# Stores of y in halves, earlier loads of x, a place of its own for the scaled x, and one shift for two batches

### What does this kernel compute?

```python
v = groupnorm(x, 32 groups)                  # per batch and group
q = einsum('bhwc,dc->bhwd', v, Wq) + bq
attn = softmax(einsum('bnc,kc->bnk', q, Mk), over the tokens n)
attn = attn / (1e-9 + attn.sum over k)
out = einsum('bnk,ck->bnc', attn, Mv) + bv
mean, var = out.mean(axis=(0, 1)), out.var(axis=(0, 1))    # over all batches and tokens
out = (out - mean) * rsqrt(var + 1e-5) * gamma + beta + v
y = x + where(out > 0, out, 0.2 * out)
```

### What does the change do?

Each tile of y is stored by two DMAs, one for each half of a partition's row (4 KB), each as soon as its half is ready. Loads of x for tiles 12 to 15 are issued one step after the store of their slot rather than four; the later ones stay at four. The scaled x gets a tile of its own in place of `stage` slot 1; attention slots 14 to 21 lie in `stage` slots 1 and 2, and GpSimd scales tiles 0 and 1 ahead of the norm's guess; the spread of the first scale moves into pass 1. The shift of the logits is computed for two batches by one set of matmuls. Wq is loaded after tile 7 of x rather than ahead of tile 2.

```diff
@@ -30,11 +30,14 @@
 ATTN_SLOTS = 3
 X_SLOTS = 12
 
-A2_MAIN = 18
-A2_SLOTS = A2_MAIN + 4
+A2_MAIN = 14
+A2_SLOTS = A2_MAIN + 8
 HL_SLOTS = 4
 EARLY = 6
 X2_AHEAD = 8
+
+X2_FIRST = 11
+FIRST_LOADS = 4
 GROUP = 1
 
 LATE_ATTN = 11
@@ -144,10 +147,10 @@
 
         r_bc = sb("r_bc", [P, 2, CC])
         T_bc = sb("T_bc", [P, 2, CC])
+        xr = sb("xr", [P, 2, 4, CC])
 
         xs = stage[:, :, :].rearrange("p s (j c) -> p s j c", j=4)
         zs = stage[:, 0, :].rearrange("p (s c n) -> p s c n", s=2, c=CM)
-        xr = stage[:, 1, :].rearrange("p (s t c) -> p s t c", s=2, t=4)
 
         attn_late = stage[:, :, :].rearrange("p s n -> p (s n)")[:, 0:LATE_ATTN * 4 * (K + 1)]\
             .rearrange("p (n t k) -> p n t k", n=LATE_ATTN, t=4)
@@ -166,7 +169,7 @@
         var_p = ps[:, 6, 3 * K:3 * K + CH]
         misc = ps[:, 7, :]
         gmean_p, gvar_p, dev_p, sq_p = (misc[:, 8 * i:8 * i + CH] for i in range(4))
-        lshift_p = misc[:, 32:33]
+        lshift_p = misc[:, 32:34]
         mean_p = misc[:, 40:40 + CH]
 
 
@@ -313,13 +316,13 @@
 
             return (attn_ready, n + 1) if late(n) is None else (attn_ready_act, late(n) + 1)
 
-        def T_p(b):
+        def spread_p(b):
 
             return misc[:, CC:2 * CC] if b == 0 else aux_b[:, CC:2 * CC]
 
         def attn2_slot(n):
             q = n % A2_SLOTS
-            return attn2[:, q, :] if q < A2_MAIN else stage[:, 2, (q - A2_MAIN) * 4 * K:(q - A2_MAIN + 1) * 4 * K]
+            return attn2[:, q, :] if q < A2_MAIN else stage[:, 1 + (q - A2_MAIN) // 4, (q - A2_MAIN) % 4 * 4 * K:((q - A2_MAIN) % 4 + 1) * 4 * K]
 
         def loads(sem_list, n):
 
@@ -335,8 +338,6 @@
                 sp.dma_start(vecs[CH * n:CH * n + CH, :], v.rearrange("(c p) -> c p", p=P)).then_inc(vecs_loaded, 16)
             sp.dma_start(MvS0, Mv.rearrange("(c p) k -> p c k", p=P)).then_inc(mv_loaded, 16)
             for i in range(1, STAGE):
-                if i == 2:
-                    sp.dma_start(WqS, Wq.rearrange("(d p) c -> p d c", p=P)).then_inc(wq_loaded, 16)
                 sp.dma_start(stage[:, i, :], x_st[i]).then_inc(x_loaded[i], 16)
 
             for s in range(STEPS):
@@ -359,6 +360,9 @@
                 if n < NS:
                     sp.wait_ge(xt_ready, 2 * (n - STAGE + 1))
                     sp.dma_start(stage[:, n % STAGE, :], x_st[n]).then_inc(x_loaded[n % STAGE], 16)
+                if n == SB - 1:
+
+                    sp.dma_start(WqS, Wq.rearrange("(d p) c -> p d c", p=P)).then_inc(wq_loaded, 16)
                 n = tile_at(s, LAG_LOGITS)
                 if n is not None and n >= NS - X_SLOTS:
                     sp.wait_ge(logits_ready, n + 1)
@@ -378,15 +382,15 @@
 
             for g in range(0, NS, GROUP):
 
-                for i in range(g, g + GROUP):
-                    q = i % X_SLOTS
-                    for h in range(2):
-                        sp.wait_ge(y_ready[h], i + 1)
-                    sp.dma_start(y_st[i], ring[:, q, :]).then_inc(y_stored[q], 16)
-                for n in range(g + X2_AHEAD, g + X2_AHEAD + GROUP):
-                    if X_SLOTS <= n < NS:
+                q = g % X_SLOTS
+                for h in range(2):
+                    sp.wait_ge(y_ready[h], g + 1)
+                    sp.dma_start(y_st[g][:, 2 * h * C:2 * (h + 1) * C], ring[:, q, 2 * h * C:2 * (h + 1) * C]).then_inc(y_stored[q], 16)
+                for n in (g + X2_FIRST, g + X2_AHEAD):
+                    early = X_SLOTS <= n < X_SLOTS + FIRST_LOADS
+                    if early and n == g + X2_FIRST or X_SLOTS + FIRST_LOADS <= n < NS and n == g + X2_AHEAD:
                         q = n % X_SLOTS
-                        sp.wait_ge(y_stored[q], 16 * (n // X_SLOTS))
+                        sp.wait_ge(y_stored[q], 32 * (n // X_SLOTS))
                         sp.dma_start(ring[:, q, :], x_st[n]).then_inc(x2_loaded[q], 16)
                 for n in range(g + A2_SLOTS, g + A2_SLOTS + GROUP):
                     if n < NS:
@@ -394,7 +398,7 @@
                         sp.wait_ge(attnT_ready, n - A2_SLOTS + 1)
                         sp.dma_start(attn2_slot(n), attn_dram[n]).then_inc(attn2_loaded[q], 16)
             for q in range(X_SLOTS):
-                sp.wait_ge(y_stored[q], 16 * ((NS - q + X_SLOTS - 1) // X_SLOTS))
+                sp.wait_ge(y_stored[q], 32 * ((NS - q + X_SLOTS - 1) // X_SLOTS))
 
         @block.gpsimd
         def _(pool):
@@ -488,10 +492,8 @@
                 pool.tensor_tensor(xr[:, i % 2, :, :], xr[:, i % 2, :, :],
                                    T_bc[:, b % 2, :].unsqueeze(1).to_broadcast([P, 4, CC]), ALU.add).then_inc(xr_ready, 1)
 
-
-            pool.wait_ge(late_spilled, 16 * LATE_ATTN)
-            pool.wait_ge(gram_done, NS)
             scale_x(0)
+            scale_x(1)
             pool.wait_ge(var_b_ready, 1)
             pool.tensor_tensor(guess[:, :], var_b[:, :], half_neg[:, :], ALU.pow).then_inc(bn_guess, 1)
 
@@ -499,7 +501,6 @@
             pool.wait_ge(bn_s_ready, 1)
             pool.tensor_tensor(MvT2[:, :, :], MvC[:, CM:CH, :], bn_s[:, CM:CH].unsqueeze(2).to_broadcast([P, CM, K]),
                                ALU.mult).then_inc(MvT2_ready, 1)
-            scale_x(1)
             add_constant(0)
             add_constant(1)
             for i in range(2, NS):
@@ -539,8 +540,9 @@
             for s in range(STEPS):
                 if s == 3:
                     setup1()
-                if 5 <= s < 5 + CH:
-                    setup2(s - 5)
+                if SB <= s < SB + 2:
+                    setup2(2 * (s - SB))
+                    setup2(2 * (s - SB) + 1)
                 if s == 10:
                     pe.wait_ge(setup_sbuf, 5)
 
@@ -558,15 +560,16 @@
                 b = batch_at(s, 1)
                 if b is not None:
                     pe.wait_ge(chan_ready, b + 1)
-                    if b >= 1:
-                        pe.wait_ge(lbias_ready, b)
+                    if b >= 2:
+                        pe.wait_ge(lbias_ready, b // 2)
                     pe.matmul(gmean_p, gavg[:, :], chan[:, :, 0], start=True, stop=True).then_inc(gmean_ready, 1)
 
                 b = batch_at(s, 3)
-                if b is not None:
+                if b is not None and b % 2:
+
                     pe.wait_ge(shift_ready, b + 1)
                     for c in range(CH):
-                        mm = pe.matmul(lshift_p, AT[:, c, :], shift[:, b, c:c + 1], start=(c == 0), stop=(c == CH - 1))
+                        mm = pe.matmul(lshift_p, AT[:, c, :], shift[:, b - 1:b + 1, c], start=(c == 0), stop=(c == CH - 1))
                     mm.then_inc(lshift_ready, 1)
 
                 n = tile_at(s, LAG_LOGITS)
@@ -598,6 +601,15 @@
                     pe.wait_ge(spread_ready, b + 1)
                     pe.matmul(gvar_p, gavg[:, :], spread[:, :], start=True, stop=True).then_inc(gvar_ready, 1)
 
+                if s == NS + LAG_LOGITS:
+
+                    pe.wait_ge(rstd_ready, B)
+                    pe.wait_ge(lbias_ready, B // 2)
+                    for c in range(CM):
+                        mm = pe.transpose(spread_p(0)[:, c * P:(c + 1) * P], rstd[:, 0, CM + c:CM + c + 1].to_broadcast([P, P]),
+                                          ident[:, :])
+                    mm.then_inc(r_psum, 1)
+
                 n = tile_at(s, LAG_TURN)
                 if n is not None:
                     pe.wait_ge(probs_ready, n + 1)
@@ -640,7 +652,7 @@
                 pe.wait_ge(MvS_ready, b + 1)
 
                 if b == 0:
-                    pe.wait_ge(r_bc_ready, 1)
+                    pe.wait_ge(*attn_done(NS - 1))
                 else:
                     pe.wait_ge(T_bc_ready, b)
                 for c in range(CM):
@@ -649,13 +661,9 @@
 
             def spread_scale(b):
 
-                if b == 0:
-                    pe.wait_ge(rstd_ready, B)
-                    pe.wait_ge(*attn_done(NS - 1))
-                else:
-                    pe.wait_ge(Wc_lo_ready, b + 1)
+                pe.wait_ge(Wc_lo_ready, b + 1)
                 for c in range(CM):
-                    mm = pe.transpose(aux_b[:, CC + c * P:CC + (c + 1) * P], rstd[:, b, CM + c:CM + c + 1].to_broadcast([P, P]),
+                    mm = pe.transpose(spread_p(b)[:, c * P:(c + 1) * P], rstd[:, b, CM + c:CM + c + 1].to_broadcast([P, P]),
                                       ident[:, :])
                 mm.then_inc(r_psum, 1)
 
@@ -665,7 +673,7 @@
                     pe.wait_ge(bn_self, 8)
                 pe.wait_ge(r_bc_ready, b + 1)
                 for c in range(CM):
-                    mm = pe.transpose(T_p(b)[:, c * P:(c + 1) * P], Tcol[:, b, CM + c:CM + c + 1].to_broadcast([P, P]),
+                    mm = pe.transpose(spread_p(b)[:, c * P:(c + 1) * P], Tcol[:, b, CM + c:CM + c + 1].to_broadcast([P, P]),
                                       ident[:, :])
                 mm.then_inc(T_psum, 1)
 
@@ -725,7 +733,6 @@
 
 
 
-            spread_scale(0)
             turn_attn(0)
```

(22 more changed lines are left out.)

### What does the profiler show before the change?

How to read it: one execution, slowest core, us unless ns; L and a number is a source line. 1 busy time by engine, 2 the same in 40 slices (tenths; PEclk the granted TensorE clock), 3 DMA queues, 4 the chain that set the end, 5 groups by cost and what they waited for, 6 DMA issues and landing times.

```text
span 1520.6 us, 27318 instructions
## 1 busy us (share of the span) xinstructions
PE 1455.3 (96%) x9619; PEld 1233.8 (81%) x9619; DVE 1239.7 (82%) x2276; ACT 1033.5 (68%) x1665; POOL 1275.3 (84%) x726
## 2 busy tenths in 40 slices
PE   6899999999999999999998999999999999999996
PEld 6677777778777787777677999999888888888895
DVE  5678888888888888888776888888888878888785
ACT  4678877888778887788664666666555555555564
POOL 0469999989999899999866999998888888888895
PEclk9999999999999999999999999999999999999998
DMA  9656666666666666665587999999999999999996
GB/s 345 222 208 226 224 216 229 219 225 221 218 231 218 227 216 222 228 219 205 191 286 248 367 423 423 422 422 423 423 423 423 423 423 423 423 423 421 424 424 276
DMA packets 98278, 473.38 MB, mean 311 GB/s; under 512 B 10320, under 2 KB 16992, under 8 KB 48992
## 3 DMA queue, kind: packets, MB, share of 16 engines
q1 hardware_dynamic: 98144, 471.65, 79.6%
HBM read 303.83 MB, written 167.77 MB: 310 GB/s over the span
## 4 chain that ended last, share of the span: by engine, by line
PE 62%; SPq 24%; DMA 7%; DVE 2%; issue 1%; POOL 1%; ACT 1%; POOLq 0%; DVEq 0%; ACTq 0%
PE ps L585 14%; PE ps L554 14%; PE ps L592 12%; SPq L385 9%; SPq L390 8%; SPq L395 6%; DMA out_dram<-ring 5%; PE ps L618 4%; PE ps L610 4%; PE ps L711 2%; PE ps L699 2%; DMA ring<-in_x_dram 1%; PE ps L721 1%; PE ps L723 1%; PE ps L722 1%
## 5 line engine op out<-in xcount | busy, mean ns | idle before, releaser
L480 POOL TENSOR_TENSOR stage<-ring,r_bc 128x1024 f32<-128x1024 f32 x128 | 307.0, 2398 | 84.5 <-DMA ring<-in_x_dram 48.8
L1029 DVE BATCH_NORM_STATS2 bnst<-ring 128x6 f32<-128x512 f32 x512 | 316.2, 680 | 52.9 <-ACT ring L796 52.4
L488 POOL TENSOR_TENSOR stage<-stage,T_bc 128x1024 f32<-128x1024 f32 x128 | 306.5, 2395 | 12.6 <-ACT T_bc L872 1.7
L448 POOL TENSOR_TENSOR x_hl<-ring,x_hl 128x1024 fp32r<-128x1024 f32 x123 | 292.6, 2379 | 27.2 <-ACT x_hl L851 27.2
L1136 DVE TENSOR_TENSOR ring<-ps,ring 128x1024 f32<-128x1024 f32 x256 | 300.6, 1215 | 3.5 <-ACT ps L893 1.4
L893 ACT ACTIVATE ps<-ps 128x512 f32<-128x512 f32 x256 | 149.0, 582 | 196.6 <-DVE ps L1130 196.4
L796 ACT ACTIVATE ring<-ps 128x1024 f32<-128x1024 f32 x256 | 248.2, 1021 | 49.7 <-PE ps L554 48.1
L1130 DVE TENSOR_TENSOR ps<-ps,stage 128x512 f32<-128x512 f32 x256 | 177.2, 697 | 116.0 <-POOL stage L488 62.7
L554 PE MATMUL ps<-ident,stage 128*128 128x128 f32 x2048 | 249.7, 276 | 11.2 <-DMA stage<-in_x_dram 8.9
L592 PE MATMUL ps<-x_hl,A_hl 128*128 128x512 f32 x768 | 249.4, 460 | 3.8 <-POOL A_hl L463 3.8
L887 ACT ACTIVATE stage<-ps,Tcol,rstd 128x512 f32<-128x512 f32 x256 | 188.4, 782 | 85.8 <-PE ps L723 85.7
(11 more groups left out here) (140 smaller groups left out, 2652.0 us busy)
## 6 DMA issues: line engine op xcount, KB each, us to landing
stage<-in_x_dram SPq DMA_DIRECT2D x128, 1024.0 KB, 5.0
ring<-in_x_dram SPq DMA_DIRECT2D x128, 1024.0 KB, 21.7
out_dram<-ring SPq DMA_DIRECT2D x128, 1024.0 KB, 21.7
attn_spill<-attn SPq DMA_DIRECT2D x117, 256.0 KB, 2.2
attn<-attn_spill SPq DMA_DIRECT2D x108, 256.0 KB, 20.4
stage<-attn_spill SPq DMA_DIRECT2D x20, 256.0 KB, 20.4
attn_spill<-stage SPq DMA_DIRECT2D x11, 256.0 KB, 4.0
ring<-in_L_conv_Wq_dram SPq DMA_DIRECT2D x1, 1024.0 KB, 8.4
```

The costliest lines, as they stand in the source:

```text
L448: pool.tensor_tensor(x_hl[:, n % 3, 1, :, :].rearrange("p c n -> p (c n)"), ring[:, n % X_SLOTS, (CH - XSPLIT) * ST:CH * ST], x_hl[:, n % ...
L480: pool.tensor_tensor(xr[:, i % 2, :, :], xt, r_bc[:, b % 2, :].unsqueeze(1).to_broadcast([P, 4, CC]), ALU.mult).then_inc(xr_scaled, 1)
L488: pool.tensor_tensor(xr[:, i % 2, :, :], xr[:, i % 2, :, :], T_bc[:, b % 2, :].unsqueeze(1).to_broadcast([P, 4, CC]), ALU.add).then_inc(xr ...
L1029: ins = dve.bn_stats(bnst[:, s // SB % 2, c, s % SB, :], ring[:, s % X_SLOTS, c * ST:(c + 1) * ST])
```

### How long did it take before?

| | before |
|---|---|
| median of 3 runs | 1520.48 us (1520.15 to 1524.84) |
| profiled execution: its time, its span | 1522.34 us, 1520.6 us |
| busy PE, DVE, ACT, POOL | 96%, 82%, 68%, 84% |
| DMA over the span | 471.65 MB in the main queue, 311 GB/s mean |
| packets under 8 KB, all | 48,992 of 98,278 |

### What did the forecast say?

Pass 1 was taken as bound by TensorE, pass 2 by DMA. The terms summed as 6.5 + 1.5 + 2 + 2.3 + 1.2 - 5 = 8.5 us less, 1512 us, between 1503 and 1520.

### What happened to the run time?

About level: a run takes 0.42% less time than it did.

| | before | after |
|---|---|---|
| median | 1520.32 us (8 runs beside those of after) | 1515.24 us (1513.44 to 1516.43, 8 runs) |
| ratio after / before | | 0.9958, 95% interval 0.9945 to 0.9971 |
| profiled execution: its time, its span | 1522.34, 1520.6 us | 1515.3, 1513.5 us |
| packets under 8 KB, all | 48,992 of 98,278 | 83,808 of 116,710 |

The kernel is 5.1 us faster by the medians, 6.4 us by the ratio and 7.1 us between the two profiled spans. For the same 471.65 MB there are 18,432 more packets: 128 more rows for each of the 128 stores, 16,384, and 16 small packets for each of the 128 second DMAs, 2,048.

A forecast was written before the change was run, and what follows sets the result against it.

The forecast's parts named there:

- What bounds each pass: Whole kernel: pass 1 runs at TensorE's pace, pass 2 is bound by DMA at 423 GB/s.
- The shift: Pass 1: one set of shift matmuls for two batches takes 8 of 16 sets off TensorE's chain, 6.5 us less.
- The start: Start of pass 1: the chain's load of x no longer stands behind Wq's 1 MB; 1.5 us less, at most 2.5.
- The seam: Between the passes: scaled x made earlier, so GpSimd's guess is not late, and one spread leaves the chain; 2 us less.
- Early loads: Start of pass 2: four loads of x pulled three tiles forward use idle DMA time, 2.3 us less.
- The last half store: End of pass 2: only half a store, 0.5 MB, is left to do; 1.2 us less.
- 4 KB rows: Pass 2 stores: 8 more rows per tile on each DMA engine, 6 ns each, cost 0.05 us a tile, about 5 us.
- The strongest way to the other side: Pass 2 stores: a 4 KB row costs 20 ns, 120 full tiles lose 19 us against 13.5 won; 1526 us.

### Why was the prediction right, and where its terms missed?

The forecast was 8.5 us less, 1512 us in a range of 1503 to 1520; the kernel took 1515.24 us, 5.1 us less than the median of 1520.32 beside it, and 6.4 us less by the ratio of 0.9958. The main cause of the gain is that pass 2, bound by DMA, begins 9.8 us earlier in the trace (first half of y at 809.1 instead of 819.0 us); its store in two DMAs takes back 3.6 us (with each tile stored by one DMA again the ratio falls from 0.9958 to 0.9934). Of the 9.8 us, 3.5 are the shift for two batches (with one set of matmuls per batch again the kernel took 1519.88 us, ratio 0.9987, 4.4 us of loss), and 2.4 are a small VectorE operation in the seam that no longer runs beside GpSimd's scaling of tile 1 (with that scaling put back late, 1516.60 us, ratio 0.9975, 2.6 us of loss).

A whole time spreads by some us from one execution to the next, but in the traces the stretches of pass 1 and of the seam repeat to 0.2 us where the kernels do the same work and the granted clock is the same. The table has them for all eight profiled kernels, in us, with the granted clock at 50 to 55 and at 745 to 750 us and its lowest in the seam (3 us windows). The last guess is that of the last batch in pass 1.

| kernel | first logit matmul to last guess | to var_b | to first half of y | to last half of y | clock at 50, 745, seam |
|---|---|---|---|---|---|
| before | 688.0 | 66.4 | 13.5 | 690.3 | 0.71, 1.00, 0.50 |
| after | 683.2 | 68.2 | 8.5 | 692.7 | 1.00, 0.66, 1.00 |
| each tile stored by one DMA | 684.7 | 66.2 | 10.0 | 688.4 | 0.66, 1.00, 0.64 |
| two DMAs of 64 partitions | 683.1 | 66.2 | 10.0 | 694.3 | 1.00, 1.00, 0.60 |
| one DMA with 4 KB rows | 684.6 | 66.2 | 10.0 | 689.4 | 0.66, 1.00, 0.66 |
| no early loads | 683.0 | 66.2 | 10.0 | 695.6 | 1.00, 1.00, 0.65 |
| one shift set per batch | 688.1 | 66.4 | 10.0 | 693.3 | 0.66, 1.00, 0.58 |
| tile 1 scaled late | 683.1 | 66.2 | 12.5 | 693.3 | 1.00, 1.00, 0.50 |

Step by step:

- **What bounds each pass: right.** Work taken from TensorE's chain in pass 1 and from the seam reached the end of the kernel, and pass 2's rate is DMA's: 1.02 share, 423 GB/s before and 415 after.
- **The shift, 8 sets at 0.8 us = 6.5 us: over-sized.** It measured 4.4 us by the ratios and 3.5 in the traces: with 16 sets and a clock of 0.66 at 50 us the stretch to the last guess takes 688.1 us, with 8 sets and the same clock 684.6. The 0.78 us that the chain of waits shows for a set is not all won when the set goes; 0.43 us is. What the chain meets in its place was not tried. The 4.8 us between the profiled executions of before and after hold 1.5 us that are the clock's: with 8 sets the stretch takes 684.6 us at 0.66 and 683.1 at 1.00, and both occur with the same code of pass 1.
- **The start, 1.5 us: the size came out, but it was not tested by itself.** The first logit matmul starts 1.7 us earlier in the trace (49.3 instead of 51.0). The load of x lands 2.7 us earlier, and one of that is lost to the wait for Wq, which now comes late. The start is the same in all seven changed kernels; six have this matmul at 48.1 to 49.3 us and one at 53.0, so one execution of the kernel before isn't enough to size the gain.
- **The seam, 2 us: under-sized; it gave 5.1 us in the trace, of which 3.5 repeat.** The wait of the guess for GpSimd was seen (from 1.7 us to 0.1); with that mended and tile 1 still scaled late the seam takes 12.5 us of the 13.5 before. Missed was bn_o: a VectorE operation on 4 elements a partition took 2.30 us while GpSimd scaled tile 1, and 0.15 us once that scaling had been done before; with only that scaling put back late it took 2.30 us again, the seam 12.5 us instead of 10.0, and the kernel 2.6 us more (ratio 0.9975). The term had been read from GpSimd's rows alone, and its new order freed VectorE too. By the Trainium skill (GPSIMD Engine Reference, Specifications) GpSimd shares its SBUF interfaces with VectorE, with contention for VectorE instructions that have two SBUF inputs; bn_o has two, and the trace agrees. The last 1.5 us, from 10.0 to 8.5, are TensorE's clock: before, it is 0.50 at 812 to 815 us, the level of 1.2 GHz, after TensorE had been busy for 0.69 us of the 3 from 806 to 809; in the profiled execution of after it is 1.00 (2.4 GHz) throughout the seam. All six edits of the changed kernel had it down to 0.50 to 0.66 at this place, so those 1.5 us are not to be counted on.
- **Early loads, 2.3 us: right.** Without them pass 2 took 2.3 to 2.9 us longer (695.6 us against 692.7 to 693.3); they fill DMA at 825 to 835 us, and a dip at 855 to 860 us is what they leave behind.
- **The last half store, 1.2 us: missed as told.** From the landing of the last load to the end it takes 20.6 us before and 20.9 after. Stores queue up there: DMA still moves 378 GB/s at 1500 to 1505 us. The gain at the end has another form: 5.6 MB move behind the last load's landing instead of 3.7, so 1.9 MB, 4.6 us of DMA time at 415 GB/s, no longer lie ahead of it.
- **4 KB rows, 5 us: the right net size by the wrong cause, which is luck.** DMA time per tile (2.36 MB) rose by 0.11 us, from 5.58 at 423 GB/s to 5.69 at 415, twice the estimate of 0.05. One DMA per tile with 4 KB rows ran at 420 GB/s and had a ratio of 0.9937, nearly the 0.9934 of whole stores; so the rows are 0.04 us a tile, and the second DMA 0.07, which the prediction had at nothing. That these 10 us of DMA time (measured from 900 to 1480 us) cost only 3.6 us is the tail's doing: the kernel with halves pushes stores there, and that with whole stores can't fill DMA in its last 9 us before the last load (355 GB/s).

That the sum stayed in its range owes something to errors that cancel: the shift gave 3 us less than forecast and the last half store 1.2 less, the seam 1.5 more and the stores in halves took 1.4 less.

In the traces the difference adds up: 1.7 us to the first logit matmul, 4.8 to the last guess, -1.7 to var_b, 5.1 in the seam, -2.4 in pass 2 and -0.3 at the end make 7.1 us (unrounded). The -1.7 is the clock: in this execution alone it is 0.66 at 745 to 750 us, and the stretch takes 68.2 us where the seven others have 66.2 to 66.4. Without the three losses of clock (of these two executions before has the ones at 50 us and in the seam, 1.5 us each, and after the one at 745 us, 1.9) 6.0 us are left, between the 5.1 of the medians and the 6.4 of the ratio. What stays open is up to 1 us of pass 2: the early loads' 2.3 to 2.9 less the 4.3 us between whole stores and halves should lose 1.4 to 2.0, and the trace has 2.4. Why the clock is lost at 50 us in some executions and not in others, in the same code, was not tried.

The strongest way to the other side, 20 ns for a 4 KB row and 1526 us, did not come: by the step from 423 to 420 GB/s a further row costs about 5 ns on its engine (0.04 us for 8 rows).

### What carries over to other kernels?

Where a pass is bound by DMA, count the DMAs as well as the rows: cutting each 1 MB store in two to start half of it earlier cost more than it brought here, where DMA was already busy throughout (a share of 1.02). Halves for the last tiles alone were not tried. Whatever lies ahead of such a pass is worth its full time, and there a tiny VectorE operation beside a long GpSimd one is worth a look: move the GpSimd work to where VectorE only waits. A loss of rate in the steady part isn't the loss at the end: see what the tail, which waits for its last load, can take in. And before a difference of 1 or 2 us between two traces is given to a change, compare the granted clock in the same stretch: here one loss of it is worth 1.5 to 1.9 us, as much as most terms of the sum.

### What did the runs show of the hardware?

- VectorE's tensor_tensor on 128x4 took 0.15 us alone and 2.30 us when GpSimd's tensor_tensor on 128x1024 (2.53 us) had begun 0.25 us ahead of it: it ended with the GpSimd operation. Both sides occur twice or more: 2.30 in the kernel before and with tile 1 scaled late, 0.15 in the six others. MvS, 128x256 from two SBUF inputs, took 0.74 us at the seam and 2.4 us (median) in the whole kernel before, where GpSimd is nearly always at work; after, its fastest took 0.42 us and its median 2.05.
- Every DMA of this queue brings about 16 packets under 512 B: 2,568 of them beside 159 issued DMAs, 3,367 beside 209. The Trainium skill (DMA: Bandwidth & Descriptors, Why a DMA increments its semaphore by 16 and not by 1) says that a DMA runs on up to 16 engines and that the last descriptor of each engine that takes part is a write of +1 to the semaphore. Sixteen small packets a DMA agree with that in number; what they hold the trace doesn't show.
- Behind the last load (1500 to 1505 us) stores of 64 partitions with 8 KB rows moved 244 GB/s at a DMA share of 0.93, where stores of 128 partitions with 4 KB rows moved 378 at 0.93. Why was not tried.
- Loads of x took less time from issue to landing the shorter the rows of the stores in the queue ahead, and the more DMAs they came in: 22.0 us with whole stores, 20.0 with two DMAs of 64 partitions and 8 KB rows, 19.5 with one DMA of 4 KB rows, 17.9 with two, at rates that differ by 2%. So fewer bytes stood in the queue. A queue that holds a number of pieces and not of bytes would do this; that is an inference, not shown.
- TensorE's granted clock is not the same in every execution of the same code. In pass 1, the same in six kernels, it was 0.66 at 50 to 55 us in two and 1.00 in four, and the stretch from the first logit matmul to the last guess took 684.6 to 684.7 and 683.0 to 683.2 us. At 745 to 750 us one kernel of eight had 0.66, and took 1.9 us longer there.
